# The first softmax pass taken by pairs of heads: two banks, one max instruction, mask in 64-row pieces

## What was changed

`row_max` goes by pairs of heads. For each query tile it writes the scores of head 2 a2 into the first and of head 2 a2 + 1 into the second of two adjacent banks; tiles alternate between banks 0, 1 and banks 2, 3. One `tensor_reduce` reads both banks and writes two maxima. In the causal attention the mask is added in two 64-row pieces per head, with a stored bf16 copy of the mask's halves (`half_mask_q`), in place of one 128-row matmul; the copy is loaded and converted once, at the start. One semaphore per bank pair is raised in place of one per bank. `LENGTH` has 8 entries of (2.3, 2.3) in place of 16 of (1.2, 1.2).

```diff
-    "row_max": {"bank0": 1, "bank1": 1, "bank2": 1, "bank3": 1},
+    "row_max": {"bank1": 2, "bank3": 2},
...
-"row_max": (1.2, 1.2)
+"row_max": (2.3, 2.3)
...
-        part = [("stack", 0)] + [("row_max", (h, causal)) for h in range(H)] + [("max_rows", 0)]
+        part = [("stack", 0)] + [("row_max", (a2, causal)) for a2 in range(HP)] + [("max_rows", 0)]
...
         def row_max_t(c, s, arg):
-            h, causal = arg
-            if h == 0:
+            a2, causal = arg
+            if a2 == 0:
                 pe.wait_ge(c.sem("stacked"), c.past("stacked"))
-            r = head_rows(h, NSTACK)
+                for b in (0, 2):
+                    pe.wait_ge(c.drained(b), c.fill_before(b))
             for qt in range(NT):
                 n = (qt + 1) * P if causal else T
-                pe.wait_ge(c.drained(qt), c.fill_before(qt))
-                last = pe.matmul(bank(s, qt)[:, 0:n], stacks(s, QS)[r, h // 2, qt * P:(qt + 1) * P],
-                                 stacks(s, KS)[r, h // 2, 0:n], start=True, stop=not causal)
+                k = qt % 2
+                pe.wait_ge(c.drained(2 * k + 1), c.fill_before(2 * k + 1, qt // 2))
+                for par in range(2):
+                    r = head_rows(par, NSTACK)
+                    last = pe.matmul(bank(s, 2 * k + par)[:, 0:n], stacks(s, QS)[r, a2, qt * P:(qt + 1) * P],
+                                     stacks(s, KS)[r, a2, 0:n], start=True, stop=not causal)
                 if causal:
-                    last = pe.matmul(bank(s, qt)[:, qt * P:n], identb[:, :], maskb[:, 0, :], start=False, stop=True)
-                last.then_inc(c.fills(qt), 1)
+                    for half in range(2):
+                        for par in range(2):
+                            r = slice(64 * par, 64 * par + 64)
+                            last = pe.matmul(bank(s, 2 * k + par)[:, qt * P + 64 * half:n], half_ident[r, half, :],
+                                             half_mask_q[r, half, 64 * half:P], start=False, stop=half == 1)
+                last.then_inc(c.fills(2 * k + 1), 1)
                 if qt == 1:
                     yield

         def row_max_v(c, s, arg):
-            h, causal = arg
+            a2, causal = arg
             for qt in range(NT):
                 n = (qt + 1) * P if causal else T
-                v.wait_ge(c.filled(qt), c.fill(qt))
-                v.tensor_reduce(minus_max(s)[:, qt, h:h + 1], bank(s, qt)[:, 0:n], AXX, ALU.max, negate=True).then_inc(c.drains(qt), 1)
+                k = qt % 2
+                v.wait_ge(c.filled(2 * k + 1), c.fill(2 * k + 1, qt // 2))
+                v.tensor_reduce(minus_max(s)[:, qt, 2 * a2:2 * a2 + 2], both_banks(s, k, n), AXX, ALU.max,
+                                negate=True).then_inc(c.drains(2 * k + 1), 1)
                 if qt == 1:
                     yield
```

More of the change, by code:

```diff
@@ L139 @@
     "moe0_in": (19, 9, 6), "moe0_first": 4, "moe0": (2, 2), "moe0_out": (3.5, 7), "linear": (9, 4, 4), "project": (2, 3), "ret_in": (11, 6), "stack": (7, 7),
-    "ret_pair_first": 2, "ret_pair": 2, "ret_out": (2, 6, 13), "attn_in": 9, "lat_in": (6, 3, 6), "row_max": (1.2, 1.2), "max_rows": 6,
+    "ret_pair_first": 2, "ret_pair": 2, "ret_out": (2, 6, 13), "attn_in": 9, "lat_in": (6, 3, 6), "row_max": (2.3, 2.3), "max_rows": 6,
     "attend_first": (1.2, 1.8, 1.8, 1.8), "attend": (1.8, 1.8, 1.8, 1.8), "attend_turn2": (1.8, 1.8, 1.8, 2.4), "attend_turn3": (1.8, 1.8, 1.8, 2.4), "attended": 5,
@@ L318, in network @@
         identb = sb("identb", [P, P], BF16)
-        maskb = sb("maskb", [P, 2, P], BF16)
         half_ident = sb("half_ident", [P, 2, P], BF16)
         half_mask = sb("half_mask", [P, 2, P], BF16)
+        half_mask_q = sb("half_mask_q", [P, 2, P], BF16)
         selb = sb("selb", [3 * 2 * NS, 2 * NS], BF16)
@@ L1360, in max_rows_v @@
         def max_rows_v(c, s, arg):
-            for b in range(4):
+            for b in (1, 3):
                 v.wait_ge(c.drained(b), c.fill_past(b))
@@ L1695, in network @@
         PAIRS = x.shape[0]
-        WEIGHT_LOADS = (3 + 2 * 2 * 2) * 16
+        WEIGHT_LOADS = (3 + 3 * 2 * 2) * 16
         def half_stage(n, half):
@@ L1715, in _ @@
             sp.dma_start(Rt[:, :], rows.to_broadcast([P, R_WIDTH])).then_inc(setup["weights_loaded"], 16)
-            for n, name in enumerate(("ident", "mask_k")):
+            for n, name in enumerate(("ident", "mask_k", "mask_q")):
                 at = C_AT[name][0]
@@ L1779, in _ @@
             v.tensor_copy(sel8b[:, :], const("sel8")[0:3 * E, :])
-            v.tensor_copy(maskb[:, 0, :], const("mask_q"))
-            v.tensor_copy(maskb[:, 1, :], const("mask_k"))
             for half in range(2):
@@ L1784, in _ @@
                 v.tensor_copy(half_mask[:, half, :], half_stage(1, half))
+                v.tensor_copy(half_mask_q[:, half, :], half_stage(2, half))
             dve.wait_ge(setup["A_exp"], 1)
```

## What the kernel has to compute

```python
scores = jnp.einsum('bhqd,bhkd->bhqk', q, k) * scale
causal = jnp.triu(jnp.ones((s, s), dtype=bool), k=1)      # L1_attn_b alone
scores = jnp.where(causal[None, None], -jnp.inf, scores)  # L1_attn_b alone
attn = jax.nn.softmax(scores, axis=-1)
out = jnp.einsum('bhqk,bhkd->bhqd', attn, v)
```

## Baseline

| | |
|---|---|
| median of 3 runs | 7229.8 us (7221.32 to 7236.04) |
| the profiled execution's own time | 7239.51 us |
| its span in the profile | 7237.7 us |
| TensorE (PE) busy | 5268.5 us, 73% |
| VectorE (DVE) busy | 3986.9 us, 55% |
| ScalarE (ACT) busy | 2556.9 us, 35% |
| chain that ended last | PE 47%, DVE 25%, ACT 11%, issue 9%, DMA 4%, POOL 3% |
| of it the first pass | scores (L1343) 5%, max (L1356) 5% |
| mean granted TensorE clock | 0.798 of full speed |

### Its profile

The page is one execution under the profiler, slowest core; times in us unless marked ns, Lnnn a source line. Parts: engine busy times, 40 slices in busy tenths (PEclk is TensorE's granted clock), DMA queues, the critical chain, the costliest instruction groups (busy, mean ns, idle before and its releaser), DMA issues.

```text
span 7237.7 us, 62015 instructions
## 1 busy us (share of the span) xinstructions
PE 5268.5 (73%) x22636; PEld 2406.7 (33%) x22636; DVE 3986.9 (55%) x7760; ACT 2556.9 (35%) x3394; POOL 954.5 (13%) x437
## 2 busy tenths in 40 slices
PE   4655777777876777777776678777787767777857
PEld 2232243233324233334232324323323423432423
DVE  5656665527654765534763575562666375654133
ACT  2322523254342442245324243324433434233413
POOL 2202200003101220001200121010220022000000
PEclk8776887788878797788778789768877868777968
DMA  1000001000001000100000000020000000010010
GB/s 69 0 16 15 0 17 30 15 4 16 14 1 28 6 0 17 30 14 3 17 14 17 17 1 17 1 43 4 8 10 14 17 17 0 17 30 15 2 30 2
DMA packets 54782, 106.77 MB, mean 15 GB/s; under 512 B 8128, under 2 KB 43712, under 8 KB 47936
## 3 DMA queue, kind: packets, MB, share of 16 engines
q1 hardware_dynamic: 54464, 102.66, 6.5%
HBM read 74.18 MB, written 28.44 MB: 14 GB/s over the span
## 4 chain that ended last, share of the span: by engine, by line
PE 47%; DVE 25%; ACT 11%; issue 9%; DMA 4%; POOL 3%; SPq 1%; DVEq 0%; POOLq 0%; ACTq 0%; PEldq 0%
PE bank L1431 6%; PE bank L1579 6%; PE bank L1569 6%; PE bank L1343 5%; DVE arena L1356 5%; ACT arena L1472 4%; PE bank L669 4%; PE bank L1404 3%; PE bank L909 3%; DVE arena L702 3%; PE bank L919 2%; DVE arena L697 1%; POOL arena L708 1%; PE bank L445 1%; ACT L1472 1%
## 5 line engine op out<-in xcount | busy, mean ns | idle before, releaser
L1472 ACT ACTIVATE arena<-bank 128x1024 f32<-128x1024 f32 (+3 forms) x768 | 704.7, 918 | 741.0 <-PE bank L1404 481.2
L1356 DVE TENSOR_REDUCE arena<-bank 128x1 f32<-128x512 f32 (+3 forms) x1536 | 850.5, 613 | 193.8 <-PE bank L1343 126.8
L1343 PE MATMUL bank<-arena 48*128 48x512 bf16 (+3 forms) x1536 | 674.2, 507 | 273.9 <-DVE arena L1356 180.8
L708 POOL TENSOR_TENSOR arena<-arena 128x1024 f32<-128x1024 f32 x256 | 603.6, 2358 | 1679.9 <-DVE arena L702 1667.4
L1431 PE MATMUL bank<-arena 128*9 128x512 f32 (+3 forms) x3072 | 770.8, 582 | 8.4 <-ACT arena L1472 8.4
L702 DVE TENSOR_TENSOR_SCAN arena<-arena 128x1024 f32<-128x1024 f32 x256 | 687.5, 2686 | 56.4 <-ACT arena L682 49.1
L669 PE MATMUL bank<-arena,consts 128*128 128x512 f32 x1024 | 598.7, 716 | 70.5 <-POOL arena L708 70.5
L439 POOL TENSOR_TENSOR small<-small,mhalf 128x4 f32<-128x4 f32 x120 | 122.1, 1018 | 3573.1 <-DVE small L424 3572.4
L1569 PE MATMUL bank<-arena,weights 128*128 128x512 f32 x1024 | 522.2, 638 | 77.9 <-ACT arena L1588 77.9
L1579 PE MATMUL bank<-weights,arena 128*128 128x128 f32 x4096 | 502.5, 282 | 34.1 <-DVE arena L1600 34.1
L1404 PE MATMUL bank<-arena 51*128 51x512 bf16 (+2 forms) x1536 | 303.4, 384 | 305.7 <-ACT arena L1472 239.1
(11 more groups left out here) (285 smaller groups left out, 6929.6 us busy)
## 6 DMA issues: line engine op xcount, KB each, us to landing
parts<-arena SPq DMA_DIRECT2D x128, 192.0 KB, 3.1
arena<-parts SPq DMA_DIRECT2D x128, 192.0 KB
arena<-parts SPq DMA_DIRECT2D x128, 128.0 KB
weights<-in_wts SPq DMA_DIRECT2D x1, 9213.0 KB, 27.8
arena<-in_tables SPq DMA_DIRECT2D x32, 256.0 KB, 2.9
arena<-parts SPq DMA_DIRECT2D x128, 64.0 KB
X<-in_x SPq DMA_DIRECT2D x8, 256.0 KB, 3.3
out<-X SPq DMA_DIRECT2D x8, 256.0 KB, 2.3
```

The source lines that it names most:

```text
L708: g.tensor_tensor(BX(s, n), BX(s, n), CB(s, n).unsqueeze(1).to_broadcast([P, 2, T]), ALU.mult).then_inc(c.raises("state_c"), 1)
L1343: last = pe.matmul(bank(s, qt)[:, 0:n], stacks(s, QS)[r, h // 2, qt * P:(qt + 1) * P], stacks(s, KS)[r, h // 2, 0:n], start=True, stop=not ...
L1356: v.tensor_reduce(minus_max(s)[:, qt, h:h + 1], bank(s, qt)[:, 0:n], AXX, ALU.max, negate=True).then_inc(c.drains(qt), 1)
L1472: a.activation(pair_probs(s, kt, n), both_banks(s, 0, n), ACT.Exp, scale=SCORE_SCALE).then_inc(c.drains(1), 1)
```

## A guess before measuring

TensorE's scores and VectorE's max were taken to share the first pass, 5% of the chain each. Savings of 56 us causal, 32 us unmasked and 17 us VectorE made 105 us, 1.5%: 7125 us, between 7040 and 7212 us.

## Timing with the edit

Run time stayed within half a per cent, down by 0.37%.

The changed kernel took 7203.6 us (median of 20 runs, 7191.2 to 7216.8) against 7233.6 us of the kernel before in 20 runs beside it: a ratio of 0.9963 with a 95% interval of 0.9956 to 0.9971. It is faster by 30 us, less than a third of the 105 us that were forecast.

A forecast was written before the change was run, and what follows sets the result against it.

The forecast's parts named there:

- the shifted alternation of the two slots: Order of both slots' sections: its shift costs more than the first pass gains, about 7260 us; slower given 0.10.
- TensorE's part: First-pass scores and mask: 8 times 7 us, 56 us, in causal attentions; about 2 us in each of 16 unmasked, 32 us.
- the pair of 0.39 us in the second pass: Second pass, heads on different TensorE rows: two 512-column matmuls ran in 0.39 us, taken as model for the first pass.
- the 561 ns of a single matmul: First-pass scores on TensorE: one 512-column matmul takes 561 ns, set against two in 0.39 us in the second pass.
- VectorE's part: First-pass max: halving the count of max instructions adds some 17 us of VectorE's own saving.
- The 144 ns that a lone instruction pays: First-pass max: each instruction pays some 144 ns of its own; merging 1536 into 768 saves 111 us where they stand alone.
- The 27 ns in a burst: Back-to-back maxima in unmasked attentions: 563 ns each against 536 ns of elements, so merging saves about 27 ns each, 21 us.
- The rival of long sections: First pass: sections twice as long, released by pairs, hold up the other slot's matmuls and scans; about 7260 us, slower 0.10.

## Looking back

### Why the prediction was wrong

- **The measured outcome, and its main cause.** A gain of 105 us was forecast and 30 us were measured (7233.6 to 7203.6 us). The main cause is the order of the sections. With the sections of all other stages kept in their old places the same matmuls, masks and max instructions took 7129.6 us, 104 us less than the kernel before; the order that the change brought takes 74 us of it back. The table counts a pair's pass as 2 x 2.3 in place of 4 x 1.2, and this alone moves 290 of 636 other sections against the other slot. With the entry counted as 2.4 in place of 2.3, and nothing else changed, the kernel took 7135.5 us. The kernel before with its entry changed from 1.2 to 1.15 became 36 us slower.
- **The step that failed.** The prediction named the shifted alternation of the two slots, but only as the way to a slower kernel, at 7260 us and with a chance of 0.10, and put no term for it into the sum. It should have been a term, and it measured 74 us: the diff changes the table that fixes every engine's stream, so what one stage saves depends on what then lies beside all the others. That the 7203.6 us lie inside the stated range of 7040 to 7212 us is due to the width of that range and does not support the sum.
- **TensorE's part** was put at 56 us for the causal passes and 32 us for the unmasked ones, 88 us. With the order held and the max still taken bank by bank, the matmuls side by side, with the mask in pieces and the release by pairs, gave 72 us by the ratio and 77 us by the medians (7222.1 to 7145.1 us). No run parts the causal passes from the unmasked ones. The mechanism held: two 512-column matmuls took 0.61 us at the granted clock of 0.50 where one had taken 0.60, and VectorE took the pass over. Over the whole chain scores and mask fell from 418 to 63 us and the max rose from 338 to 607 us. The rows behind this step were not alike, though: the pair of 0.39 us in the second pass stood at a granted clock of 1.00, and the 561 ns of a single matmul are a mean over both clock levels. At 1.00 a single score matmul of 512 columns took 0.39 us as well (at 1029.12 us in the trace of the kernel before). Two in the time of one is right; two in less time than one, as 0.39 beside 0.561 us reads, is not.
- **VectorE's part** was put at 17 us. Taking two maxima in one instruction gave 27 us with the order held and 31 us in the order that the change brought. The 144 ns that a lone instruction pays was right, 143 ns measured (two of 680 ns became one of 1217). The 27 ns in a burst was wrong: 13 pieces of the chain in 7.32 us were read as 563 ns each, but the timeline of the kernel before has 14 maxima back to back in 8.45 us from the same start, 604 ns each, so that the 7.32 us hold some 12 of them; and after the change a pair takes 1147 ns, so merging saves some 62 ns even back to back. The page VectorE: DVE Perf Modes of the Trainium skill, in its section on the TRN2 errata, gives 120 cycles at 0.96 GHz beside one for each element for a PSUM source; worked out as an estimate that is 125 ns and 1.04 ns an element. The trace of the kernel before comes near it by the means of its instructions, with 144 and 1.05 ns (278 ns for 128 elements, 680 for 512); merging in a burst saves less, the 62 ns.
- **Where luck came in.** With the order held the two parts add up to 99 to 104 us, next to the 105 us forecast. That is in part luck: TensorE's part was 11 to 16 us too high and VectorE's 10 us too low.
- **The rival of long sections.** The prediction also feared that sections twice as long, released by pairs, would hold up the other slot. With long sections at the old total length the kernel was 6 us slower than with short ones, within the uncertainty.
- **What stays open.** Where in the order the 74 us go. What is shown is which part of the change pays: the matmuls side by side are worth 72 to 77 us in the old order and 35 us in the new one, the merging 27 and 31 us. In the new order TensorE was also busy 68 us longer with the same matmuls, at a mean granted clock of 0.830 in place of 0.842; whether that is a cause of the loss or comes with it is open. One late spot was found, in which a transfer followed 28 us after another in place of 18, with the other slot's 10 us of matmuls ahead on TensorE. Exchanging the two sections there brought it to 14 us and the kernel from 0.9963 to 0.9956 of the time before, which is within the intervals; the other slot started 7 us later there.

### What to carry to other kernels

In a kernel whose engine streams are laid out ahead by a table of lengths, a change of a stage and a change of its entry in the table are two changes: make the first with the order of everything else held, measure, and only then move the table. When two matmuls are laid side by side, price the engine that reads them next; here it had 338 us of the chain before and 607 after. Compare two variants of a stage only at the same order: against the kernel before in the old order the matmuls side by side seemed to bring nothing (7234.4 against 7233.4 us), against the kernel before in the new order they brought 35 us. A late spot found by comparing two traces is not yet a gain: when it was put right here, one slot moved forward by 13.6 us, the other back by 7.0 us, and the time stayed within its interval.

### What the runs showed that was not expected

Changing one entry of a schedule table by 4% (2.3 to 2.4, or 1.2 to 1.15), with no matmul and no max more or less, moves this kernel by 36 to 68 us, 0.5 to 0.9%, more than the measured effect of the change (0.37%). The profiles show only 4 more activation table loads in the new order (285 against 281, of 1.28 us each, some 5 us). And the same matmuls side by side are worth 72 to 77 us in one order and 35 us in the other.
